# Graph attention: three VectorE operations take an operand from PSUM, and the copy of the sums moves behind the addition

### What does this kernel compute?

```
k_e, q_e, v_e = (k[src], q[dst], v[src])
a = (kw * q_e).sum(-1) * pri[:, etype].T / np.float32(np.sqrt(D))
amax = jax.ops.segment_max(a, dst, num_segments=n)
ea = jnp.exp(a - amax[dst])
att = ea / jax.ops.segment_sum(ea, dst, num_segments=n)[dst]
h = jax.ops.segment_sum(m * att[:, :, None], dst, num_segments=n).reshape(n, H * D)
```

### What does the change do?

VectorE's addition reads the sum bank instead of the SBUF copy; ScalarE's copy waits for that addition, runs one unit later and covers the last 32 partitions alone. ScalarE takes the exponential twice, once into a PSUM bank that the messages read, once into SBUF for the sum of the weights. The forward scan writes into the second half of the scores' bank. The distances get along with one bank in place of two, and TensorE's waits are changed to fit.

```diff
--- before.py
+++ after.py
@@ -1149,7 +1149,6 @@
                 index_now = t("index", [P, RING, STEPS], I32)
                 resets = t("resets", [P, 2, EDGES + 1])
                 scores = t("scores", [P, 2, STEPS, BATCH, H])
-                forth = t("forth", [P, 2, EDGES])
                 guard = t("guard", [P, 2, EDGES])
                 minus_ident = t("minus_ident", [P, P])
                 weighted = t("weighted", [P, 2, BATCH, STEPS, H, HW])
@@ -1166,13 +1165,15 @@
                 scores_turned, forth_ready, guard_ready = s("scores_turned"), s("forth_ready"), s("guard_ready")
                 scores_moved, guard_turned, weights_ready = s("scores_moved"), s("guard_turned"), s("weights_ready")
                 ends_kept, measured, straight_ready = s("ends_kept"), s("measured"), s("straight_ready")
+                weights_kept = s("weights_kept")
                 ready, cleared, loaded = s("ready"), s("cleared"), s("loaded")
                 block = ph.enter_context(nc.Block())
 
                 q_bank, sum_bank = (bank[0], bank[1]), (bank[5], bank[6])
-                distance_bank, score_bank, guard_bank = (bank[2], bank[7]), bank[3], bank[4]
+                distance_bank, weight_bank = bank[2], bank[7][:, 0:EDGES].rearrange("p (u c h) -> p u c h", u=STEPS, c=BATCH)
+                score_bank, forth, guard_bank = bank[3][:, 0:EDGES], bank[3][:, EDGES:2 * EDGES], bank[4]
                 flat_resets = step_resets.rearrange("k e -> (k e)").rearrange("(o n) -> o n", o=1)
-                LAG, MADE = BATCH, 2
+                LAG, MADE, LAST_QUARTER = BATCH, 2, slice(P - 32, P)
 
                 @block.sync
                 def _(sp):
@@ -1194,7 +1195,7 @@
                                 part = slice(start, start + EDGES + 1) if U.fixed else bass.ds(start, EDGES + 1)
                                 sp.dma_start(resets[c * H:(c + 1) * H, U.turn, :],
                                              flat_resets[:, part].to_broadcast([H, EDGES + 1])).then_inc(resets_in[U.turn], 16)
-                        done = U.shift(-LAG - 1)
+                        done = U.shift(-LAG - 2)
                         if done.exists:
                             sp.wait_ge(sums_kept, done.n + 1)
                             sp.dma_start(spilled[done.at(), :], sums[P - 1:P, done.c, :]).then_inc(row_out[done.c], 16)
@@ -1202,7 +1203,7 @@
                     load_terms(0, 0, 0)
                     load_terms(1, 1, 0)
                     loads = load_next(sp, loaded)
-                    over_units(sp, step, late=LAG + 1)
+                    over_units(sp, step, late=LAG + 2)
                     sp.wait_ge(loaded, 16 * loads)
                     for r in range(BATCH):
                         sp.wait_ge(row_out[r], 16 * (NG // BATCH))
@@ -1235,9 +1236,9 @@
 
                         if done.exists:
                             agg = AGG[:, done.tile(dve), :].rearrange("p a c -> p (a c)")
-                            dve.wait_ge(sums_kept, done.n + 1)
+                            dve.wait_ge(summed, done.n + 1)
                             need(dve, added, done.n)
-                            v.tensor_tensor(agg, agg, sums[:, done.c, :], ALU.add).then_inc(added, 1)
+                            v.tensor_tensor(agg, agg, sum_bank[done.r % 2][:, 0:H * HW], ALU.add).then_inc(added, 1)
 
                         if U.exists:
                             dve.wait_ge(multiplied, U.n + 1)
@@ -1251,19 +1252,19 @@
                             into = weighted[:, late.turn, late.c]
                             v.tensor_tensor(into[:, :, :, 0:DH],
                                             rows[:, late.slot, :, D:2 * D].rearrange("p u (h d) -> p u h d", h=H),
-                                            into[:, :, :, DH:HW].to_broadcast([P, STEPS, H, DH]),
+                                            weight_bank[:, :, late.c, :, None].to_broadcast([P, STEPS, H, DH]),
                                             ALU.mult).then_inc(messages_ready, 1)
 
                         if U.c == BATCH - 1 and U.exists:
                             dve.wait_ge(resets_in[t], (U.fills * 16 * BATCH))
                             dve.wait_ge(scores_turned, U.w + 1)
                             need(dve, guard_ready, U.w)
-                            v.tensor_tensor_scan(forth[:, t, :], resets[:, t, 0:EDGES], score_bank[:, 0:EDGES],
+                            v.tensor_tensor_scan(forth, resets[:, t, 0:EDGES], score_bank,
                                                  -BIG, ALU.add, ALU.max).then_inc(forth_ready, 1)
                             dve.wait_ge(forth_ready, U.w + 1)
                             need(dve, guard_turned, U.w - 1)
                             need(dve, ends_kept, U.w - 1)
-                            v.tensor_tensor_scan(guard[:, t, ::-1], resets[:, t, EDGES:0:-1], forth[:, t, ::-1],
+                            v.tensor_tensor_scan(guard[:, t, ::-1], resets[:, t, EDGES:0:-1], forth[:, ::-1],
                                                  -BIG, ALU.add, ALU.max).then_inc(guard_ready, 1)
                     over_units(dve, step, late=LAG + 2)
 
@@ -1286,12 +1287,12 @@
                                                             start=(k == 0), stop=(k == PARTS - 1))
                             last.then_inc(queried, 1)
                         if ahead.exists:
-                            into = distance_bank[ahead.r % 2]
+                            into = distance_bank
                             terms = edge_terms[:, ahead.turn]
                             first = ahead.c * EDGES
                             if ahead.c == 0:
                                 pe.wait_ge(terms_in[ahead.turn], ahead.fills * 16)
-                            need(pe, onehot_ready, ahead.n - 1)
+                            need(pe, onehot_ready, ahead.n)
                             nc.tensor.matmul(into[:, 0:EDGES], node_terms[:, :], terms[:, first:first + EDGES],
                                              start=True, stop=True).then_inc(distanced, 1)
                         if U.c == 0 and U.shift(-LAG).exists:
@@ -1305,6 +1306,8 @@
                             pe.wait_ge(messages_ready, late.n + 1)
                             pe.wait_ge(straight_ready, late.n + 1)
                             need(pe, sums_kept, late.n - 1)
+                            if late.c == 0:
+                                pe.wait_ge(weights_kept, late.w + 1)
                             for u in range(STEPS):
                                 last = nc.tensor.matmul(sum_bank[late.r % 2][:, 0:H * HW],
                                                         straight_onehot[:, late.c, u * P:u * P + P],
@@ -1313,13 +1316,13 @@
                             last.then_inc(summed, 1)
                         if U.c == BATCH - 1 and U.exists:
                             pe.wait_ge(scored, U.n + 1)
-                            need(pe, forth_ready, U.w)
+                            need(pe, guard_ready, U.w)
                             for u in range(STEPS):
                                 last = nc.tensor.transpose(score_bank[:, u * P:u * P + P],
                                                            scores[:, t, u].rearrange("p c h -> p (c h)"), ident[:, :])
                             last.then_inc(scores_turned, 1)
 
-                            need(pe, weights_ready, U.w)
+                            need(pe, weights_kept, U.w)
                             for u in range(STEPS):
                                 last = nc.tensor.matmul(guard_bank[:, u * P:u * P + P], ident[:, :],
                                                         scores[:, t, u].rearrange("p c h -> p (c h)"),
@@ -1332,15 +1335,18 @@
                     act.wait_ge(ready, 1)
 
                     def step(U):
-                        ahead, made, done = U.shift(3), U.shift(MADE - LAG), U.shift(-LAG - 1)
+                        ahead, made, done = U.shift(3), U.shift(MADE - LAG), U.shift(-LAG - 2)
                         o = 1 - U.turn
                         if U.c == 0 and U.shift(-LAG).exists:
                             act.wait_ge(guard_turned, U.w)
+                            need(act, messages_ready, U.n - BATCH)
+                            nc.scalar.activation(bank[7][:, 0:EDGES], guard_bank[:, 0:EDGES],
+                                                 ACT.Exp).then_inc(weights_ready, 1)
                             need(act, summed, U.n - 2 * BATCH)
                             nc.scalar.activation(weighted[:, o, :, :, :, DH],
-                                                 guard_bank[:, 0:STEPS * P].rearrange(
+                                                 guard_bank[:, 0:EDGES].rearrange(
                                                      "p (u c h) -> p c u h", u=STEPS, c=BATCH),
-                                                 ACT.Exp).then_inc(weights_ready, 1)
+                                                 ACT.Exp).then_inc(weights_kept, 1)
```

(10 more changed lines are left out.)

### What does the profiler show before the change?

How to read it: one execution, slowest core, us unless ns; L and a number is a source line. 1 busy time by engine, 2 the same in 40 slices (tenths; PEclk the granted TensorE clock), 3 DMA queues, 4 the chain that set the end, 5 groups by cost and what they waited for, 6 DMA issues and landing times. The chain is left out here.

```text
span 4207.6 us, 80761 instructions
## 1 busy us (share of the span) xinstructions
PE 3465.8 (82%) x14114; PEld 2064.9 (49%) x14115; DVE 2681.6 (64%) x6070; ACT 1523.2 (36%) x5001; POOL 2764.3 (66%) x2782
## 2 busy tenths in 40 slices
PE   6967777777787787777798999999898999999986
PEld 3434444444443443444455555555555555555554
DVE  4223333333234444444799999999649999999987
ACT  2300000000000000000566666666236666666662
POOL 0067777777477777776677777777007777777761
PEclk9978988988877777777899999999999999999999
DMA  5444444444233343343677777777127777777760
GB/s 163 131 144 125 125 134 124 124 134 125 91 115 115 114 119 114 115 119 105 192 205 204 208 206 207 206 203 209 48 83 211 206 204 207 206 206 206 205 174 25
DMA packets 250024, 647.30 MB, mean 154 GB/s; under 512 B 65428, under 2 KB 107027, under 8 KB 244839
## 3 DMA queue, kind: packets, MB, share of 16 engines
q0 software_dynamic: 176128, 541.37, 44.4%
q1 hardware_dynamic: 65843, 78.80, 6.0%
q10 hardware_dynamic: 7908, 25.70, 1.8%
HBM read 577.78 MB, written 67.85 MB: 153 GB/s over the span
## 5 line engine op out<-in xcount | busy, mean ns | idle before, releaser
L968 POOL DMA_INDIRECT c_rows<-table,c_index x1368 | 1305.9, 955 | 594.8 <-issue 305.5
L1067 PE MATMUL bank<-c_rows,c_onehot 128*128 128x256 f32 x2736 | 1066.1, 504 | 423.7 <-DMA c_rows<-table,c_index 324.3
L1067 PEld LDWEIGHTS bank<-c_rows,c_onehot 128*128 128x128 f32 x2736 | 549.9, 234 | 942.5 <-DMA c_rows<-table,c_index 412.3
L857 POOL DMA_INDIRECT t1a_rows<-table,t1a_index x688 | 717.5, 1043 | 413.8 <-ACT t1a_index L839 206.6
L996 DVE TENSOR_TENSOR OWN<-OWN,bank 128x256 f32 x684 | 288.2, 421 | 991.6 <-PE bank L1067 942.4
L857 POOL DMA_INDIRECT t0a_rows<-table,t0a_index x688 | 718.7, 1045 | 244.8 <-issue 176.2
L1309 PE MATMUL bank<-t0a_weighted,t0a_straight_onehot 128*128 128x288 f32 x1376 | 417.3, 426 | 29.0 <-DVE t0a_weighted L1252 27.8
L1309 PE MATMUL bank<-t1a_weighted,t1a_straight_onehot 128*128 128x288 f32 x1376 | 417.3, 426 | 28.8 <-DVE t1a_weighted L1252 27.4
L1284 PE MATMUL bank<-QUERY,t0a_turned_onehot 128*128 x2064 | 293.0, 277 | 35.0 <-issue 31.6
L1284 PE MATMUL bank<-QUERY,t1a_turned_onehot 128*128 x2064 | 291.6, 276 | 33.6 <-issue 31.8
L989 DVE TENSOR_TENSOR c_onehot<-iota_free,local 128x256 f32<-128x256 f32 x684 | 287.0, 420 | 41.0 <-PE bank L1067 19.9
(11 more groups left out here) (300 smaller groups left out, 4783.4 us busy)
## 6 DMA issues: line engine op xcount, KB each, us to landing
c_rows<-table,c_index POOLq DMA_INDIRECT x1368, 2.8
table<-p_stage ACTq DMA_DIRECT2D x20, 1008.0 KB
table<-c_stage SPq DMA_DIRECT2D x20, 1008.0 KB
t0a_resets<-step_resets SPq DMA_DIRECT2D x344, 32.1 KB
t1a_resets<-step_resets SPq DMA_DIRECT2D x344, 32.1 KB
t0a_rows<-table,t0a_index POOLq DMA_INDIRECT x688, 3.8
t1a_rows<-table,t1a_index POOLq DMA_INDIRECT x688, 3.8
table<-c_stage SPq DMA_DIRECT2D x20, 504.0 KB
```

Of the source, the lines that this page charges most:

```text
L857: nc.gpsimd.indirect_dma_start(out=rows[:, U.slot, u, 0:width], out_offset=None, in_=table, in_offset=bass.IndirectOffsetOnAxis(ap=index_n ...
L968: nc.gpsimd.indirect_dma_start(out=rows[:, U.slot, u, :], out_offset=None, in_=table, in_offset=bass.IndirectOffsetOnAxis(ap=index_now[:, ...
L1067: last = nc.tensor.matmul(bank[U.r % 2][:, 0:D], onehot[:, U.slot, u, :], rows[:, U.slot, u, :], start=(u == 0), stop=(u == STEPS - 1))
```

### What were the times without the change?

| what | before |
| --- | --- |
| median of 3 runs | 4211.83 us (4211.35 to 4213.62) |
| profiled execution, its own time | 4209.35 us |
| its span | 4207.6 us |
| 2500 to 2700 us (layer 0 attention): PE / DVE / ACT / POOL busy | 181.85 / 187.19 / 136.00 / 154.95 us of 200 |
| granted TensorE clock, same stretch | 1.00 |
| DMA share, same stretch | 0.72 |
| DVE multiplication L1232, mean | 679 ns |
| DVE message L1252, mean | 685 ns |

### Faster or slower?

New time over old: 0.9944, so faster.

The changed kernel takes 4188.96 us (median of 5 runs, 4186.06 to 4191.65), the kernel before 4211.83 us (median of 5 runs, 4211.35 to 4213.62). The ratio is 0.9944, with a 95% interval of 0.9929 to 0.9958: faster by 22.9 us, or 0.56%.

The account below looks back on a forecast made before the run. VectorE and TensorE were taken as nearly full in attention; the 70 us from VectorE's removed wait would be nearly all lost to TensorE's new wait, leaving 5 us saved and 4207 us forecast, range 4160 to 4240 us.

Parts of the forecast that it names:

- VectorE's wait of 0.41 us a batch goes, worth 70 us if nothing takes its place: In attention, VectorE's addition stops waiting for ScalarE's copy of the sums: 0.41 us per batch, 70 us over 172 batches.
- TensorE then waits for ScalarE's copy in the batch's second unit: TensorE's sum in a batch's second unit waits for the later copy to free its bank: about 0.8 us.
- From that sum to the transposes some 5.2 us: TensorE works back to back for some 5.2 us from that sum to unit 4's transposes, starting them at about 2607.2.
- VectorE's saved time becomes a wait for the transposes: The forward scan still starts behind the transposes, so VectorE's saved 0.4 us becomes a wait for them.
- 0.03 us saved per batch, 5 us in all: Net gain in attention once the new wait takes nearly all the saving: 0.03 us per batch, 5 us in all.
- PSUM as an operand costs nothing: VectorE operands from PSUM should cost nothing: multiplication from a bank took 679 ns, the message from SBUF 685 ns.
- The way to slower, a chain 0.15 us longer per batch than added up: Exponential, copy, sum, transposes take 0.15 us more per batch, also by slower PSUM scan: 26 us, 4238 us; slower 0.30.

### Why was the prediction right, and where it was too small?

**The outcome and its cause.** The kernel went from 4211.8 to 4189.0 us, faster by 22.9 us; 4207 us was forecast, in a range of 4160 to 4240 us, and the largest chance was given to a gain of over 0.2%. The cause is the addition that takes its operand from PSUM, so that VectorE no longer waits for ScalarE's copy: this part alone took the kernel to 4170.9 us, and the part with PSUM weights, PSUM scan and a second exponential alone to 4243.4 us. Most of what the removed wait could give was held back by the new wait for the copy: moving ScalarE's copy ahead in its unit, and nothing else, took the changed kernel to 4106.0 us.

**How much of it was luck.** Two errors of opposite sign stand in the forecast. The way from the exponential to the next transposes was to become 0.03 us shorter per batch and became 0.20 us longer (7.82 to 8.02 us; these and the means below are over the 45 or 46 batches from 2400 to 2900 us). The way from the transposes to the next exponential was to stay and became 0.32 us shorter, by a pause of TensorE that the prediction doesn't name. Without the second the first alone would make 172 x 0.20 = 34 us more, an estimate of 4246 us, above the range. The wait that goes and the wait that comes were foreseen; the shrunk pause, on which the 22.9 us hang, had no term in the sum.

**VectorE's wait of 0.41 us a batch goes, worth 70 us if nothing takes its place: right as a mechanism, too small as a size.** The wait is gone from the trace. With the copy also moved ahead in its unit, the kernel came to 106 us under the kernel before. VectorE's timeline of the kernel before shows why the wait was worth more than it is listed with:

```profile
2599.43 0.68 DVE L1245 TENSOR_REDUCE t0a_scores<-t0a_rows 128x64 f32<-128x512 f32 x1
2600.15 0.69 DVE L1252 TENSOR_TENSOR t0a_weighted<-t0a_rows,t0a_weighted 128x512 f32<-128x512 f32 x1
2600.76 0.68 DVE L1232 TENSOR_TENSOR t0a_rows<-t0a_rows,bank 128x512 f32<-128x512 f32 x1
2601.80 0.46 DVE L1240 TENSOR_TENSOR t_AGG<-t_AGG,t0a_sums 128x288 f32 x1 [0.37 <-ACT t0a_sums L1369]
2602.18 0.68 DVE L1245 TENSOR_REDUCE t0a_scores<-t0a_rows 128x64 f32<-128x512 f32 x1
2602.78 0.68 DVE L1252 TENSOR_TENSOR t0a_weighted<-t0a_rows,t0a_weighted 128x512 f32<-128x512 f32 x1
2603.37 0.68 DVE L1232 TENSOR_TENSOR t0a_rows<-t0a_rows,bank 128x512 f32<-128x512 f32 x1
2603.97 0.45 DVE L1240 TENSOR_TENSOR t_AGG<-t_AGG,t0a_sums 128x288 f32 x1
```

An addition that doesn't wait starts 0.60 us after the multiplication, before that has ended; the one that waits starts 1.04 us after it. The listed 0.37 us cost 0.44 us, since the overlap is lost as well. Also the first message after the exponential starts 0.72 us after the reduction, the next one 0.60 us: VectorE waits there for the weights, too briefly to be listed. Over all batches the two steps shrank by 0.49 and 0.15 us a batch between the kernel before and the one with the copy moved ahead, 110 us over 172 batches, against the 106 us measured.

**TensorE then waits for ScalarE's copy in the batch's second unit: right, and mis-sized.** The prediction put this delay at 0.8 us; the sum now starts 1.09 us later after the exponential than it did (2.77 against 1.69 us), of which 1.02 us are listed as waiting. It took the second exponential as 0.28 us, and the two exponentials do start 0.28 us apart. What it left out is the narrow copy, taken to be as cheap as the wide one. The copy of 32 partitions takes 0.39 us, like that of 128, but its neighbours no longer overlap it, and it ends 0.13 us later. With all 128 partitions copied the changed kernel took 4157.5 us, and TensorE's wait was 0.89 us (41.6 us over 47). It also let the sum start as soon as the copy ended; in two neighbouring batches it started 0.05 and 0.25 us later.

**From that sum to the transposes some 5.2 us: right.** Measured were 5.36 and 5.13 us in two neighbouring batches, against 6.20 and 6.02 us before. The prediction's own terms add up to 1.08 + 2 x 2.1 = 5.28 us, and its delay to 0.74 us; written as 5.2 and 0.8 us, the two roundings cancel to within 0.03 us, which is all that was forecast to be saved.

**VectorE's saved time becomes a wait for the transposes: right.** It waits 0.39 us a batch there.

**0.03 us saved per batch, 5 us in all: the term that was mis-sized.** A batch got shorter by 0.12 us, and the kernel by 22.9 us. The sum of the prediction compared only the transposes' start within one batch and let everything from there to the next exponential stand as before. That stretch shrank from 3.07 to 2.75 us. TensorE used to stand still ahead of its query, 17.7 us over 46 batches (0.38 us each), in time named as issue; after the change it is 2.3 us. The pause is largest in every second batch, where the loop of eight units starts over. It came back, 13.5 and 13.8 us, in two kernels: the changed one with the addition and its copy put back as they were, and the changed one with the copy moved ahead in its unit. In both TensorE waited for VectorE's scores again (14.7 and 2.4 us, against 15.4 us before and none after). That TensorE's sequencer can work ahead through the loop's turn only when the engine isn't held up by a wait just before is an argued reason, and one run fits it badly: with the addition and its copy alone TensorE hardly waited for scores (0.5 us) and still paused for 8.5 us. No run took the loop's turn away, so why the pause shrank stays open.

**PSUM as an operand costs nothing: right for the instructions, not for what feeds them.** The message took 685 ns before and 679 after, the forward scan into PSUM 696 ns against 687 ns. But weights in PSUM need an exponential of their own, and that lies ahead of the copy in the chain that sets the batch; the whole part that it belongs to, by itself, made the kernel 31.5 us slower.

**The way to slower, a chain 0.15 us longer per batch than added up: its condition came true, its time did not.** From the exponential to the transposes the chain was 0.23 us longer than added up (0.20 us longer instead of 0.03 us shorter), by ScalarE's part and TensorE's later start behind it. The scan into PSUM, which the prediction also feared, added 9 ns. TensorE's vanished pause, 0.32 us a batch, outweighed it.

### What carries over to other kernels?

When an operation moves one unit later in an engine's order, look for who waits for the buffer that it frees, and in which unit of the loop that engine is late. Where it stands within the unit may be worth more than the change itself: 83 us here, for the same instructions. Follow a loop that crosses several engines all the way round to its own start: a term left "as before" can hide the largest saving. Read what a wait costs from the starts of the instructions around it, since a wait also takes away their overlap. The copy cut to 32 partitions took as long as the full one here, and cost the overlap with its neighbours.

### What did the runs show of the hardware?

ScalarE's instructions on 128 partitions overlap their neighbours here, and the copy on the last 32 does not. The straight one-hot, 0.42 us long, is followed after 0.32 us by the copy of 128 partitions and after 0.44 us by the copy of 32. With the copy of 128 partitions in its place, ScalarE's busy time in 500 us of attention was 362.63 us where it had been 399.35 us, and the kernel took 4157.5 us where it had taken 4189.0 us. The Trainium skill, "ScalarE: Activation LUTs", section "What ACT_TABLE_LOAD costs", gives an overlap of about 93 ns between back-to-back activations; the 0.10 us of the full-width pair agree, the pair with the 32-partition copy shows none. Whether the number of partitions does it or their place (they start at 96) no run shows.

GpSimd's gathers got shorter though nothing about them was changed. The mean of one in 2400 to 2900 us, as groups of instructions (count | busy us, mean ns | idle before it), first of the kernel before:

```profile
L857 POOL DMA_INDIRECT t0a_rows<-table,t0a_index x368 | 386.1, 1049 | 114.9 <-issue 93.6 <-DVE t0a_weighted L1252 16.7 <-ACT t0a_index L839 4.6
```

then of the changed kernel:

```profile
L857 POOL DMA_INDIRECT t0a_rows<-table,t0a_index x373 | 352.6, 945 | 148.9 <-issue 84.1 <-DVE t0a_weighted L1253 44.9 <-ACT t0a_index L839 19.8
```

and of the changed kernel with the addition and its copy put back as they were, so that only messages and scan have PSUM operands:

```profile
L857 POOL DMA_INDIRECT t0a_rows<-table,t0a_index x361 | 343.7, 952 | 157.5 <-issue 89.5 <-DVE t0a_weighted L1253 54.8 <-ACT t0a_index L839 13.1
```

With the addition alone reading from PSUM it was 1018 ns. So over these four kernels the gather is slower the more VectorE operations take both operands from SBUF, and most of it goes with the messages and the scan. The kernel's pace is not the reason: with the whole copy the mean was 945 ns and with the copy moved ahead 946 ns, as in the changed kernel, though these ran 31 and 83 us faster. GpSimd's spans are rough in the profile, and no run changed the operands of messages or scan one at a time. The Trainium skill, "SBUF — State Buffer", section "Who interferes with whom", says that a VectorE instruction with two SBUF inputs contends with a GpSimd instruction that reads SBUF; the 1049 and 945 ns agree in direction. It bought no time here that a run shows: the part that shortened the gathers most made the kernel slower, and GpSimd was idle for over 100 us of 500 in every variant.
